# Two places in the order of a steady attention unit: the last diagonal job of maxima, and the join of half 0's maxima

## What was changed

Two entries of the order. The last diagonal job of half 1 (job 17) is made beside the exponentials of round 17 instead of round 18. By `round_of`, a diagonal job in round 17 stands between the two exponential jobs' matmuls (both are of the same `e`), while in round 18 it stood behind both. VectorE joins the maxima of half 0 behind job 10, the fifth FULL job, instead of behind job 5. Only units 0 to 14 have maxima jobs in their rounds.

```diff
 FIRST = LOW + MID + FULL[0:2] + DIAGONAL[0] + FULL[2:8] + HIGH + DIAGONAL[1]
-JOIN_AT = {0: DIAGONAL[0][-1], 1: DIAGONAL[1][-1]}
+
+JOIN_AT = {0: FULL[4], 1: DIAGONAL[1][-1]}
 NR, NF = len(RING), len(FIRST)
...
 BESIDE = {0: 0, 1: 1, 2: 2, 3: 3, 4: 4, 5: 5, 6: 6, 7: 7, 8: 8, 9: 9, 10: 10, 11: 11, 12: 12, 13: 13, 14: 14, 15: 15,
-          16: 16, 18: 17}
+          16: 16, 17: 17}
 VALUES = {0: 10, 1: 11, 3: 0, 5: 1, 6: 2, 7: 3, 9: 4, 11: 5, 13: 6, 15: 7, 17: 8, 19: 9}
```

## The computation

```python
x = x + 0.5 * ffn(layernorm(x))          # ffn: x @ kernel + bias, plus low-rank adapters picked by gate
x = x + attn(layernorm(x))
x = x + 0.5 * ffn(layernorm(x))

def attn(x, Wq, bq, Wk, bk, Wv, bv, Wo, bo):     # x: (2, 1024, 512), 32 heads of 16
    q, k, v = (x @ W.T + b, split in heads)       # for each of q, k, v
    scores = jnp.einsum('bhqd,bhkd->bhqk', q, k) / math.sqrt(hd)
    scores = jnp.where(causal, scores, -jnp.inf)
    att = softmax(scores)
    return (att @ v) @ Wo.T + bo
```

## The kernel as it stood

| what | value |
|---|---|
| time, median of 3 (lowest, highest) | 817.45 us (812.65, 818.35) |
| profiled execution: its own time, its span | 814.04 us, 812.3 us |
| mean granted TensorE clock, share of full speed | 0.973 |
| PE, DVE, ACT, POOL busy over the span | 93%, 72%, 52%, 29% |
| 440 to 460 us: PE, DVE, ACT busy of 20 us | 18.51, 16.58, 14.34 us; granted clock 1.00 |
| one steady unit, round 0 to the next unit's round 0 | 447.55 to 474.30 us |
| join of half 0 in that unit, four operations | 0.19, 0.18, 0.17, 0.21 us, begun at 456.82, 457.05, 457.26, 457.57 us |

### Profiler output for the unedited kernel

How to read it: one execution, slowest core, us unless ns; L and a number is a source line. 1 busy time by engine, 2 the same in 40 slices (tenths; PEclk the granted TensorE clock), 3 DMA queues, 4 the chain that set the end, 5 groups by cost and what they waited for, 6 DMA issues and landing times. The chain is left out here.

```text
span 812.3 us, 16803 instructions
## 1 busy us (share of the span) xinstructions
PE 753.2 (93%) x5324; PEld 476.3 (59%) x5324; DVE 587.0 (72%) x848; ACT 419.7 (52%) x849; POOL 232.1 (29%) x436
## 2 busy tenths in 40 slices
PE   4899999999887999999999999999999899979997
PEld 3678888888655445444544455444544445658885
DVE  4768647576476688888888988898898775345763
ACT  2433232142012577877787778777788674422121
POOL 4344223342101023112321232213314522235541
PEclk9999999999996699999999999999999899999999
DMA  9845253351983755676558745775488404326811
GB/s 295 242 136 224 63 198 126 129 192 47 231 190 95 124 69 73 80 103 86 70 69 106 89 72 72 91 102 77 76 145 141 79 10 63 133 68 134 207 52 52
DMA packets 68573, 93.64 MB, mean 115 GB/s; under 512 B 29820, under 2 KB 30332, under 8 KB 68204
## 3 DMA queue, kind: packets, MB, share of 16 engines
q1 hardware_dynamic: 68236, 92.22, 54.5%
q10 hardware_dynamic: 288, 0.79, 0.5%
HBM read 57.48 MB, written 35.39 MB: 114 GB/s over the span
## 5 line engine op out<-in xcount | busy, mean ns | idle before, releaser
L1420 ACT ACTIVATE b_probs<-ps 128x512 f32<-128x512 f32 (+2 forms) x640 | 314.2, 559 | 114.2 <-PE ps L1582 111.7
L1132 DVE TENSOR_REDUCE top<-ps 128x2 f32<-128x1024 f32 (+2 forms) x256 | 228.6, 950 | 22.7 <-PE ps L1176 22.0
L1404 POOL TENSOR_SCALAR_AFFINE_SELECT b_probs<-b_probs 128x256 f32<-128x256 f32 x256 | 101.9, 409 | 357.9 <-ACT b_probs L1420 355.3
L1582 PE MATMUL ps<-early_q_pack,early_k_pack 50*128 50x512 f32 (+3 forms) x528 | 154.0, 414 | 2.4 <-ACT b_probs L1420 2.4
L1176 PE MATMUL ps<-early_k_pack,early_q_pack 48*128 48x512 f32 (+3 forms) x440 | 111.7, 382 | 20.2 <-DVE top L1132 15.2
L1176 PEld LDWEIGHTS ps<-early_k_pack,early_q_pack 48*128 48x128 f32 x440 | 65.3, 196 | 89.0 <-DVE top L1132 59.5
L1598 PE MATMUL ps<-b_probs,v_pack 128*17 128x512 f32 (+3 forms) x1056 | 114.5, 507 | 0.3
L1120 DVE TENSOR_REDUCE top<-ps 128x8 f32<-128x1024 f32 x64 | 77.3, 1223 | 40.1 <-PE ps L1191 40.0
L1582 PEld LDWEIGHTS ps<-early_q_pack,early_k_pack 50*128 50x128 f32 x528 | 73.4, 192 | 45.1 <-ACT b_probs L1420 37.7
L1582 PE MATMUL ps<-b_q_pack,b_k_pack 50*128 50x512 f32 (+3 forms) x240 | 69.9, 405 | 2.4 <-DMA b_q_pack<-neg_scr 2.4
L644 ACT ACTIVATE parts<-ps,a_b_qk 128x512 fp32r<-128x512 f32 x32 | 22.0, 689 | 89.9 <-PE ps L94 44.2
(11 more groups left out here) (176 smaller groups left out, 1206.0 us busy)
## 6 DMA issues: line engine op xcount, KB each, us to landing
early_q_pack<-q_scr SPq DMA_DIRECT2D x66, 128.0 KB, 5.3
q_scr<-parts SPq DMA_DIRECT2D x16, 512.0 KB, 2.8
k_scr<-parts SPq DMA_DIRECT2D x16, 512.0 KB, 2.8
early_k_pack<-k_scr SPq DMA_DIRECT2D x60, 128.0 KB, 5.9
v_scr<-a_v_tile SPq DMA_DIRECT2D x16, 272.0 KB, 2.2
a_x_in<-x SPq DMA_DIRECT2D x16, 256.0 KB, 2.7
x_scr<-a_x_b SPq DMA_DIRECT2D x16, 256.0 KB, 2.1
o_scr<-o_t SPq DMA_DIRECT2D x128, 32.0 KB
```

What stands on the lines that cost most here:

```text
L1132: last = dve.tensor_reduce(kinds(kind, 1, 1)[:, e, :, 0, q], banks[:, :, at:at + w], AX.X, ALU.max)
L1404: pool.affine_select(out=diagonal, in_=diagonal, compare_op=ALU.is_ge, fill=0.0, base=0, pattern=[[0, PAIRS], [1, P]], channel_multiplier= ...
L1420: act.activation(probs[:, s % PBUF, e, pairs[0]:pairs[-1] + 1, 0:w], ps[:, exp_bank(r, j), 0:len(pairs) * w].rearrange("p (r n) -> p r n", ...
L1582: mm = pe.matmul(ps[:, exp_bank(r, j), n * w:(n + 1) * w], k_pack[r][rows_of(e, SROWS), pairs[n], kt * P:(kt + 1) * P], q_pack[r][rows_of( ...
```

## Timing with the edit

The edit cost 1.1% of the run time.

The changed kernel takes 819.46 us (median of 9 runs, 814.36 to 822.97); the kernel before, with its runs beside these, 812.65 us (median of 9, 806.99 to 818.35). The ratio is 1.011, 95% interval 1.0075 to 1.0145: slower by about 1.1%. Forecast were 812 us, a gain. Each ratio in this document is an estimate of its own from the undisturbed executions of both kernels, and so is not the quotient of the two medians (here 1.008).

The account below looks back on a forecast made before the run. Three engines were taken to run almost level in the steady units, with TensorE's 17.0 us of waits for VectorE's maxima as nearly all to win. Gains of 0.1 and 0.3 us in 15 units, 6 us off 817.45, gave 812 us, range 801 to 820.

Parts of the forecast that it names:

- the price of emptying round 18: Rounds 18 and 19: without the diagonal job beside ScalarE's four short exponentials, round 19 waits about 0.3 us for a bank.
- the gain of the earlier join of half 1: Rounds 2 and 3: TensorE's waits of 0.34 and 0.46 us should mostly go, 0.6 us; net with round 19's wait, 0.3 us.
- The total of TensorE's waits for VectorE: Between 290 and 680 us: 17.0 us of recorded waits for maxima, nearly all the change can win.
- The join of half 0: Rounds 8 and 9 save 0.78 us a unit, round 13 starts 0.6 to 0.8 us late; net gain about 0.1 us.
- the later DMA steps would cost nothing: Half 0's transfers start later but have ten rounds of slack, so no cost.
- strongest way to the other side: Join stalls TensorE 0.9 us, round 19 0.5 us, waits at rounds 2 and 3 only halve: 0.2 us a unit lost, 820 us.

## Afterwards

### Why the prediction was wrong

**The main cause.** A unit of the attention has 20 rounds, and in its last two ScalarE takes four exponentials out of three PSUM banks in turn. The diagonal job, 12 matmuls for the maxima of the next unit, had been free where it stood, in round 18. There ScalarE starts on the first of them 0.53 us after the round's start, takes 0.60 us for it, and TensorE's next matmul into that bank follows 0.05 us later; TensorE can't make the last exponential's matmuls before. The diagonal job ran inside that time. Moved to round 17, where nothing was being waited for, its matmuls add their length of 0.69 us (rounds 16 and 17: 2.37 us before, 3.06 after), and rounds 18 and 19 are not shorter: the product with v starts 1.55 us after round 18 in both kernels, now behind a wait of 0.63 us. With this job alone moved the kernel took 821.08 us against 809.81 (ratio 1.0155); with the join alone moved it took 809.28 us (ratio 1.000); and with the diagonal job moved and the eight matmuls of a product with v put into round 18 as another filler, the wait of 0.63 us was gone and the steady unit was back at 26.50 us (26.47 before). That settles the place of the loss.

**The step that failed most** is the price of emptying round 18. It was foretold as a wait of 0.3 us in round 19. Measured were 0.63 us of recorded wait, and 0.69 us more in rounds 16 to 19. The mechanism was named rightly; the term was mis-sized by a factor of two. The four exponentials were taken at 0.42 us each, a quarter of a row that groups them (1.68 us); they are two forms, 0.60 and 0.38 us, and the one that TensorE waits for is of the longer, 0.60. How the 0.3 us came of them the prediction doesn't say. The trace of the kernel before allowed a better price: 0.53 us until ScalarE starts, 0.60 us for its first exponential and 0.05 us until the next matmul are 1.18 us, and TensorE filled them only with the diagonal job's matmuls among its own, which is the whole 0.69 us.

**The second step that failed** is the gain of the earlier join of half 1 (four small operations with which VectorE finishes the maxima, now over before the next unit starts). It was said that this join delays VectorE's first maxima by about 0.3 us, and that waits of TensorE of 0.34 and 0.46 us, at rounds 2 and 3, would mostly go: 0.6 us a unit. The delay was 0.19 us: VectorE's first maxima began 1.02 us after round 0 before and 0.83 us after it in the changed kernel, where VectorE had been idle for 1.74 us and waited for TensorE's first job. The wait at round 3 shrank from 0.46 to 0.37 us, with the diagonal job alone moved as well. The wait at round 2 did go, but it had stood in only two of 12 units (0.37 and 0.34 us); the unit read was not a typical one. The total of TensorE's waits for VectorE, 17.0 us between 290 and 680 us, speaks against it too: the four waits that were counted, 0.34, 0.46, 0.46 and 0.32 us in every unit of 26.5 us, would make 23 us. Rounds 0 to 5 gained 0.08 us. With both corrections the move of the diagonal job is a loss of 0.6 us a unit, where a gain of 0.3 was foretold.

**The join of half 0** came out nearly as foretold, but with the other sign in sum. Waits of 0.46 and 0.32 us at rounds 8 and 9 were to go, and round 13 was to start 0.6 to 0.8 us late. Measured: rounds 6 to 9 are 0.60 us shorter, with 0.30 us of wait left at round 9; rounds 10 to 13 are 0.70 us longer, with a wait of 0.83 us at round 13. The net is a loss of 0.1 us a unit where a gain of 0.1 was foretold, and with the join alone moved the ratio is 1.000 (0.9966 to 1.0034). That the later DMA steps would cost nothing in the steady units held: none of TensorE's waits there is for a DMA.

**The sum.** Twelve steady units are 6.7 us longer in the traces (324.29 against 317.62 us). The next two are 2.65 us shorter: a wait of 2.4 us for a DMA, followed in the kernel before by half the clock between 646 and 650 us, did not come up in the changed one. The prediction treated all 15 units as equal and had no term for this. What lies ahead of these units and behind them differs by another 2.4 us between the two traces (290.41 against 289.09 us, 148.4 against 147.3), no more than traces with the same code there differ among themselves (283.9 to 290.4 us ahead). The medians differ by 6.8 us, the ratio is 1.1%.

Why that DMA wait went was not tested by itself. It stands in all four traces of kernels that join half 0 early (2.4, 1.4, 0.6 and 2.3 us) and in neither of the two that join it late; these have a wait of 1.6 us for VectorE a unit earlier instead. The engine that issues the transfers was behind in the kernel before: half 1's maxima were joined from 633.65 us on, and their first transfer was issued at 639.26, after other transfers; in the changed kernel these are 643.36 and 646.56. With the join alone moved these two units took 57.30 us against 58.34, so the later join of half 0 may have been worth about a microsecond at this one place; one trace a kernel does not show it with certainty.

That 819.46 us lies so near the 820 us of the prediction's "strongest way to the other side", and inside its range of 801 to 820 us, is in good part luck. Both were counted from 817.45 us, a median of three; over nine executions the kernel before took 812.65. That way was a loss of 0.2 us a unit, 3 us in all, where 6.8 were measured: it had the join about right, but the waits at rounds 2 and 3 halving, 0.4 us, where 0.08 came, and 0.5 us for emptying round 18, where it was 0.69.

The Trainium skill, Perfetto Trace Analysis, section Optimizing Tensor Performance, asks for independent matmul groups to rotate through PSUM banks so that one bank's evacuation overlaps the next group's matmuls. The trace agrees, with a limit: the exponential jobs rotate through three banks, and in rounds 18 and 19 that hid ScalarE's time only with further matmuls between them, the 12 of the diagonal job or the eight of a product with v.

### What to carry to other kernels

Before moving work out of a slot, ask what the engine does there if the slot is empty. If the matmuls on either side are held apart by another engine (here 1.55 us with the job and without it), the work between them is free as long as it fits. Moved by one round, to where nothing was waited for, it cost its full length here (0.69 us). Read a wait that is to be saved in several repetitions of the loop before multiplying it by their number.

### What the runs showed of the hardware

TensorE's clock fell to half in the middle of steady work. With only the diagonal job moved, three of 12 units ran at a granted clock of 0.50 (1.2 of 2.4 GHz) for some 3 us from round 9 on, at 1.15 us each; with that job placed behind both exponential jobs of round 17, one of 12 did. TensorE's recorded waits just ahead were 0.46 and 0.32 us each time. Most of the other units of these kernels and of the kernel before have the same two waits in the same rounds and kept the full clock; the changed kernel, which has 0.30 us there, kept it too. Long waits did not decide it either: the clock was at 0.50 after the wait of 2.4 us in the kernel before and after 1.6 us with the join alone moved, and at 1.00 after 1.6 us in the changed kernel. The Trainium skill, TensorE: Matmul & The Clock Gate, section "What's actually happening", says that the clock is granted by how busy the engine has been; that the clock fell at waits fits that, but what tips the balance in one of these units and not in another stays open.
